# A fused embedding, attention and FFN kernel: V projection inside the key-group slots, moved loads, and four up banks

### What does this kernel compute?

```python
h = rmsnorm(concat(unigram[ids], ngram[hash2], ngram[hash3]) @ W + b) * norm_w
# attention: 32 query heads, 8 key/value heads, head width 16
xn = layernorm(h)
q, k, v = xn @ wq.T, xn @ wk.T, xn @ wv.T          # q and k get rotary tables
attn = softmax(causal(q @ k.T * 16 ** -0.5))
h = h + (attn @ v) @ wo.T
# FFN: 512 -> 2048 -> 512; quant(x) rounds each row to 8 bits, weights are ternary
xn = layernorm(h)
g = sigmoid(quant(xn) @ quant_w(w_gate).T)
u = quant(xn) @ quant_w(w_up).T
out = h + quant(g * u) @ quant_w(w_down).T
```

### Which lines change?

In the attention, V of sequence `i + 1` is no longer projected inside `project`, into bank 5, but in slots 0 and 1 behind the scores, half in each, into bank 7; ACT copies it out in slot 2 instead of between the copies of Q and K. ACT's layer norm of `i + 2` moves from slots 4 and 6 to between the copies of the projection, and the load of the next `h` from the end of SP's iteration to its head. The first 128 columns of the keys are written a second time into the scratch, so that each part of the stack `K` is loaded by one transfer and not two. The FFN's gate and up weights are loaded in four pieces in iterations 0 to 3, and not in two ahead of iteration 0; the fixed rows of the second stack are loaded a little earlier. In the FFN the gate has two banks and the up product four, with semaphores of their own; PE's gate product waits for the tanh that frees its bank, and its up product for the same block of the tile before.

```diff
@@ attention, SP
-                    dst = pq_d[c, :, :, t0:t0 + n, :] if u < NU - 1 else pk_d[c]
-                    sp.dma_start(dst.rearrange("a p t n -> p a (t n)"),
-                                 parts[:, :, t0:t0 + n, :].rearrange("p a t n -> p a (t n)")).then_inc(parts_out, 16)
+                    src = parts[:, :, t0:t0 + n, :].rearrange("p a t n -> p a (t n)")
+                    dst = pq_d[c, :, :, t0 * S:(t0 + n) * S] if u < NU - 1 else pk_d[c, :, :, 0:S]
+                    sp.dma_start(dst.rearrange("a p n -> p a n"), src).then_inc(parts_out, 16)
+                sp.dma_start(pk_d[c, :, :, S:KCOLS].rearrange("a p n -> p a n"), src[:, :, 0:P]).then_inc(parts_out, 16)
...
-                    sp.dma_start(K[rows, c, half, 0:S], k[a]).then_inc(stack_in[c][b], 16)
-                    sp.dma_start(K[rows, c, half, S:KCOLS], k[a, :, :, 0:P]).then_inc(stack_in[c][b], 16)
+                    sp.dma_start(K[r * HD:(r + 1) * HD, c, half, :], k[a]).then_inc(stack_in[c][b], 16)
+            def gate_and_up(i):
+                w, k = (wgq, wuq)[i // 2], slice(i % 2 * KD // 2, (i % 2 + 1) * KD // 2)
+                rows = wq_d[i * D // 2:(i + 1) * D // 2, :]
+                sp.dma_start(w[:, k, :], rows.rearrange("(k p) n -> p k n", p=P)).then_inc(gu_in, 16)
@@ start
                 load_h(2)
+                fixed_rows(1)
                 out_parts(0, 0)
                 in_stacks(0, 0, 0)
                 in_stacks(0, 0, 1)
-                fixed_rows(1)
-                for n, w in enumerate((wgq, wuq)):
-                    sp.dma_start(w[:, :, :], wq_d[n * D:(n + 1) * D, :].rearrange("(k p) n -> p k n", p=P)).then_inc(gu_in, 16)
@@ it
+                if has(i, 0, B - 3):
+                    sp.wait_ge(xn_set, QT * (i + 3))
+                    load_h(i + 3)
                 if has(i, 2, B + 2):
                     sp.wait_ge(stored[c], 16 * n)
...
-                if has(i, 0, B - 3):
-                    sp.wait_ge(xn_set, QT * (i + 3))
-                    load_h(i + 3)
+                if isinstance(i, int) and i < 4:
+                    gate_and_up(i)
@@ attention, ACT
-                    if u == NU - 1:
-                        act.wait_ge(proj_ps, (NU + 1) * i + NU)
-                        ...
-                        act.activation(vst[...], bank(TB + 2), ACT.Copy).then_inc(vst_set, 1)
+                    if u < QT and has(i, 1, B - 1):
+                        normed(i + 1, u)
+            def raw_values(i):
+                act.wait_ge(v_ps, i + 1)
+                if not (isinstance(i, int) and i == 0):
+                    act.wait_ge(v_set, 2 * i)
+                act.activation(vst[...], bank(VB + 1), ACT.Copy).then_inc(vst_set, 1)
@@ slots
-                    if has(i, 0, B - 2) and g in (4, 6):
-                        normed(i + 2, (g - 4) // 2)
+                    if has(i, 0, B - 1) and g == 2:
+                        raw_values(i + 1)
@@ attention, PE
-                    if u == NU - 1:
-                        project_values()
+            def project_values(i, q):
+                if q == 0:
+                    if has(i, 1, B):
+                        pe.wait_ge(vst_set, i)
+                    if has(i, 3, B):
+                        pe.wait_ge(den_set, 4 * (i - 3) + 4 + 2)
+                (the 4 + 4 matmuls of one q as before, into bank VB + 1)
@@ slots
                     if has(i, 0, B):
                         scores(i, c, n, g)
+                    if has(i, 0, B - 1) and g < QT:
+                        project_values(i + 1, g)
@@ FFN, PE
-                pe.wait_ge(hh_set, NFF * t + n + 1)
-                for b, w in ((GB, wgq), (UB, wuq)):
-                    for k in range(KD):
-                        m = pe.matmul(psA[:, b + n % 2, :], xq[:, u, k, :], w[:, k, n * D:(n + 1) * D], ...)
-                m.then_inc(gu_ps, 1)
+                first = isinstance(t, int) and t == 0
+                if not (first and n < 2):
+                    pe.wait_ge(th_set, NFF * t + n + 1 - 2)
+                for k in range(KD):
+                    m = pe.matmul(psG[:, n % 2, :], xq[:, u, k, :], wgq[:, k, n * D:(n + 1) * D], ...)
+                m.then_inc(gate_ps, 1)
+                if not first:
+                    pe.wait_ge(hh_set, NFF * (t - 1) + n + 1)
+                for k in range(KD):
+                    m = pe.matmul(psU[:, n, :], xq[:, u, k, :], wuq[:, k, n * D:(n + 1) * D], ...)
+                m.then_inc(up_ps, 1)
@@ FFN, ACT and DVE
-                        act.wait_ge(gu_ps, NFF * t + n + 1)
-                        act.wait_ge(hh_set, NFF * t + n + 1)
-                        act.activation(th[:, n % 2, :], psA[:, GB + n % 2, :], ACT.Tanh,
+                        act.wait_ge(gate_ps, NFF * t + n + 1)
+                        if not (isinstance(t, int) and t == 0):
+                            act.wait_ge(hh_set, NFF * (t - 1) + n + 1)
+                        act.activation(th[:, n, :], psG[:, n % 2, :], ACT.Tanh,
...
-                dve.scalar_tensor_tensor(hh[...], th[:, n % 2, :], 1.0, psA[:, UB + n % 2, :], ALU.add, ALU.mult)
+                dve.wait_ge(up_ps, NFF * t + n + 1)
+                dve.scalar_tensor_tensor(hh[...], th[:, n, :], 1.0, psU[:, n, :], ALU.add, ALU.mult)
```

More of the change, by code:

```diff
@@ L498, in attend_stage @@
         xn_set, xT_ps, xhi_set, xlo_set = (sem(n) for n in ("a_xn_set", "a_xT_ps", "a_xhi_set", "a_xlo_set"))
-        proj_ps, qe_set, vst_set, v_set = sem("a_proj_ps"), sem("a_qe_set"), sem("a_vst_set"), sem("a_v_set")
+        proj_ps, v_ps, qe_set, vst_set, v_set = sem("a_proj_ps"), sem("a_v_ps"), sem("a_qe_set"), sem("a_vst_set"), sem("a_v_set")
         r_in = [sem("a_r_in0"), sem("a_r_in1")]
@@ L562, in out_parts @@
                     sp.wait_ge(p2_set, NU * i + u + 1)
-                    dst = pq_d[c, :, :, t0:t0 + n, :] if u < NU - 1 else pk_d[c]
-                    sp.dma_start(dst.rearrange("a p t n -> p a (t n)"),
-                                 parts[:, :, t0:t0 + n, :].rearrange("p a t n -> p a (t n)")).then_inc(parts_out, 16)
+                    src = parts[:, :, t0:t0 + n, :].rearrange("p a t n -> p a (t n)")
+                    dst = pq_d[c, :, :, t0 * S:(t0 + n) * S] if u < NU - 1 else pk_d[c, :, :, 0:S]
+                    sp.dma_start(dst.rearrange("a p n -> p a n"), src).then_inc(parts_out, 16)
+                sp.dma_start(pk_d[c, :, :, S:KCOLS].rearrange("a p n -> p a n"), src[:, :, 0:P]).then_inc(parts_out, 16)
             def in_stacks(i, c, b):
                 if b == 0:
-                    sp.wait_ge(parts_out, 16 * NU * (i + 1))
+                    sp.wait_ge(parts_out, 16 * (NU + 1) * (i + 1))
                 half = slice(b * G // 2, (b + 1) * G // 2)
                 heads = slice(b * NH // 2, (b + 1) * NH // 2)
-                q = pq_d[c].rearrange("a (g d) t n -> a d g (t n)", d=HD)[:, :, half, :]
-                k = pk_d[c].rearrange("a (g d) t n -> a d g (t n)", d=HD)[:, :, half, :]
+                q, k = (d[c].rearrange("a (g d) n -> a d g n", d=HD)[:, :, half, :] for d in (pq_d, pk_d))
                 sp.dma_start(Q[KROWS:KROWS + MROWS, c, heads, :], zero_d).then_inc(stack_in[c][b], 16)
@@ L578, in in_stacks @@
                 for r, a in enumerate(K_PART):
-                    rows = slice(r * HD, (r + 1) * HD)
-                    sp.dma_start(K[rows, c, half, 0:S], k[a]).then_inc(stack_in[c][b], 16)
-                    sp.dma_start(K[rows, c, half, S:KCOLS], k[a, :, :, 0:P]).then_inc(stack_in[c][b], 16)
+                    sp.dma_start(K[r * HD:(r + 1) * HD, c, half, :], k[a]).then_inc(stack_in[c][b], 16)
             def fixed_rows(c):
@@ L624, in _ @@
             schedule(sp, it, start, B - 5)
-            sp.wait_ge(gu_in, 32)
+            sp.wait_ge(gu_in, 64)
             for c in range(2):
@@ L721, in project @@
                 for u, (t0, n) in enumerate(UNIT):
-                    if u == NU - 1:
-                        act.wait_ge(proj_ps, (NU + 1) * i + NU)
[L724 to L728, removed]
+                    act.wait_ge(proj_ps, NU * i + u + 1)
                     act.activation(qe[:, t0:t0 + n, :].rearrange("p t s -> p (t s)"),
                                    bank(SB + u)[:, 0:n * S], ACT.Copy).then_inc(qe_set, 1)
+                    if u < QT and has(i, 1, B - 1):
[4 more added lines that the diff above has]
+                    act.wait_ge(v_set, 2 * i)
+                act.activation(vst[:, :, :, :, :].rearrange("p q a g d -> p (q a g d)"), bank(VB + 1), ACT.Copy)\
+                    .then_inc(vst_set, 1)
             def part(i, u, k):
@@ L735, in part @@
                 if u == 0 and k == 0 and not (isinstance(i, int) and i == 0):
-                    act.wait_ge(parts_out, 16 * NU * i)
+                    act.wait_ge(parts_out, 16 * (NU + 1) * i)
                 act.activation(parts[:, k, t0:t0 + n, :], ro[:, t0:t0 + n, :], ACT.Copy).then_inc((p0_set, p1_set)[k], 1)
@@ L800, in start @@
                 project(0)
+                raw_values(0)
```

(69 more changed lines are left out.)

### What does the profiler show before the change?

The page is one execution under the profiler, slowest core; times in us unless marked ns, Lnnn a source line. Parts: engine busy times, 40 slices in busy tenths (PEclk is TensorE's granted clock), DMA queues, the critical chain, the costliest instruction groups (busy, mean ns, idle before and its releaser), DMA issues. The chain is left out here.

```text
span 1405.0 us, 25653 instructions
## 1 busy us (share of the span) xinstructions
PE 1244.3 (89%) x8288; PEld 816.3 (58%) x8288; DVE 1025.2 (73%) x1964; ACT 717.9 (51%) x1058; POOL 535.5 (38%) x685
## 2 busy tenths in 40 slices
PE   5999999997676899999999999988659999999997
PEld 4887877886653666666666666654223444444442
DVE  4566575674555888888888888887457888888884
ACT  3524224232325666666566566654426666666664
POOL 6443332510435776677666666773300000000000
PEclk9999999998768999999999999998879999999998
DMA  7657665524466666677766666664144555555553
GB/s 242 238 106 250 131 214 144 154 101 148 95 190 109 119 130 133 128 138 137 137 119 120 126 128 128 128 119 79 49 133 117 130 130 133 146 124 131 134 131 83
DMA packets 202858, 190.83 MB, mean 136 GB/s; under 512 B 114140, under 2 KB 148060, under 8 KB 201110
## 3 DMA queue, kind: packets, MB, share of 16 engines
q1 hardware_dynamic: 192282, 161.96, 49.2%
q0 software_dynamic: 7680, 25.17, 7.5%
q10 hardware_dynamic: 2832, 2.89, 1.0%
HBM read 121.00 MB, written 47.19 MB: 120 GB/s over the span
## 5 line engine op out<-in xcount | busy, mean ns | idle before, releaser
L743 ACT ACTIVATE stage<-a_ps 128x1536 f32<-128x1536 f32 x128 | 186.2, 1455 | 59.2 <-PE a_ps L920 59.2
L655 POOL TENSOR_SCALAR_AFFINE_SELECT stage<-stage 128x512 f32<-128x512 f32 x256 | 158.5, 643 | 64.1 <-ACT stage L743 59.3
L1026 DVE TENSOR_REDUCE a_mx<-a_ps 128x4 f32<-128x1024 f32 x128 | 155.5, 1215 | 3.7 <-PE a_ps L902 3.6
L1327 PE MATMUL f_psA<-wgq,f_xq 128*128 128x512 bf16 x512 | 133.7, 384 | 24.6 <-DMA f_xq<-f_xb 12.6
L1023 DVE TENSOR_REDUCE a_mx<-a_ps 128x4 f32<-128x512 f32 x128 | 88.1, 688 | 66.7 <-PE a_ps L896 66.5
L1306 ACT ACTIVATE f_th<-f_psA,f_sc 128x512 f32<-128x512 f32 x128 | 87.1, 680 | 93.2 <-PE f_psA L1327 93.0
L1327 PE MATMUL f_psA<-wuq,f_xq 128*128 128x512 bf16 x512 | 133.1, 383 | 0.0
L1383 DVE SCALAR_TENSOR_TENSOR f_hh<-f_th,f_psA 128x512 f32<-128x512 f32 x128 | 87.5, 683 | 54.6 <-ACT f_th L1306 52.7
L1339 PE MATMUL f_psD<-f_wdq,f_hq 128*128 128x512 bf16 x512 | 118.8, 386 | 6.4 <-DMA f_hq<-f_hs 6.2
L918 PE MATMUL a_ps<-a_Q,a_K 99*128 99x512 bf16 x256 | 81.4, 401 | 42.1 <-ACT stage L743 38.7
L256 PE MATMUL e_psY<-e_whi,e_xhi 128*128 128x512 f32 x384 | 106.8, 400 | 10.0 <-DVE e_xlo L369 10.0
(11 more groups left out here) (154 smaller groups left out, 2677.5 us busy)
## 6 DMA issues: line engine op xcount, KB each, us to landing
a_Q<-pq_scratch SPq DMA_DIRECT2D x192, 128.0 KB
e_raw<-in_w_ffn SPq DMA_DIRECT2D x12, 1024.0 KB, 8.1
pq_scratch<-a_parts SPq DMA_DIRECT2D x32, 384.0 KB, 2.6
h_scratch<-e_h SPq DMA_DIRECT2D x32, 256.0 KB, 2.2
hb<-h_scratch SPq DMA_DIRECT2D x16, 512.0 KB, 4.1
stage<-h_scratch SPq DMA_DIRECT2D x16, 512.0 KB, 5.2
h_scratch<-stage SPq DMA_DIRECT2D x16, 512.0 KB, 4.8
f_hb<-h_scratch SPq DMA_DIRECT2D x32, 256.0 KB, 2.8
```

Of the source, the lines that this page charges most:

```text
L655: pool.affine_select(out=v, in_=v, compare_op=ALU.is_ge, fill=0.0, base=0, pattern=[[0, REP], [1, P]], channel_multiplier=-1).then_inc(cau ...
L743: act.activation(PR[:, g % 3, :], bank(TB, 3), ACT.Exp, scale=HD ** -0.5).then_inc(exp_set, 1)
L1026: dve.reduce_max(mx[:, 1, REP * g:REP * (g + 1)], bank(SB + 1, 2).rearrange("p (h k) -> p h k", h=REP), axis=AX.X)\
L1327: m = pe.matmul(psA[:, b + n % 2, :], xq[:, u, k, :], w[:, k, n * D:(n + 1) * D], start=(k == 0), stop=(k == KD - 1))
```

### How long did it take before?

| what | value |
| --- | --- |
| time, median of 3 (lowest, highest) | 1402.95 us (1402.25, 1408.72) |
| the profiled execution's own time, its span | 1406.71 us, 1405.0 us |
| busy over the span: PE, DVE, ACT, POOL | 1244.3, 1025.2, 717.9, 535.5 us |
| steady attention, 550 to 900 us: PE, DVE, ACT, POOL busy | 329.12, 303.40, 221.83, 249.92 us of 350 |
| attention start, 350 to 420 us: PE busy | 45.90 us of 70 |
| steady FFN, 1080 to 1280 us: PE (888 matmuls), DVE, ACT busy | 195.07, 166.75, 131.68 us of 200 |
| steady FFN, starts of two gate/up groups of four matmuls with no wait between | 1102.43 and 1103.29 us |
| steady FFN, PE's weight loads at the gate product waiting for DVE's `hh`, 1080 to 1280 us | 17.3 us in 28 waits |
| granted PE clock, steady attention and steady FFN | 0.99, 1.00 |

### What happened to the run time?

Change in run time: -3.3%.

The kernel after takes 1358.57 us (median of 4, 1356.48 to 1361.97) against 1403.77 us (median of 4, 1402.25 to 1408.72): a ratio of 0.9674, 95% interval 0.9642 to 0.9706. The profiled execution took 1359.39 us, its span is 1357.7 us.

A forecast was written before the change was run, and what follows sets the result against it. The prediction took PE to bound the kernel in the steady attention and FFN. It summed 20 us (V projection), 12 us (start and first sequence) and 11 us (FFN) to 43 us, so 1360 us, range 1343 to 1382.

The forecast's parts named there:

- V projection: Attention slots 0 and 1: V's 1.78 us of PE per iteration fits into waits for ACT; up to 25 us, 20 counted.
- this give-back: Attention: POOL's rotary work awaits the Q copy and reaches the first causal mask barely in time; 20 counted of 25 us.
- Start of the attention: Weights behind the stacks and half the K transfers to issue remove most of PE's 12.63 us wait for K: 10 us.
- First sequence: Attention's first sequence: the same moves of weights and K transfers give 2 us more.
- FFN: FFN: PE's gate waits for a bank DVE frees, 14 us over 32 tiles; nearly all goes, 11 us counted.
- the four up banks: FFN: four up banks, with the gate bank freed by the tanh, remove nearly all of 14 us of waits; 11 counted.
- The other side: POOL and DVE set slot length, layer norms delay scores by up to 1.6 us per iteration: 1410 us; slower given 0.02.

### Why was the prediction right, and where its steps were not?

The kernel was forecast at 1360 us, 43 us faster, in the range 1343 to 1382; it takes 1358.57 us, 45.2 us faster, and the two traces differ by 47.3 us. The main causes of the outcome are three. The V projection, moved from ahead of the eight slots into two of them, makes most of 20.2 us in the running attention: put back alone, that stretch is 14.2 us longer. An earlier place of two small transfers, the fixed rows of the second stack, makes 12.2 of the 14.0 us at the attention's start when it alone is added to the kernel before. And separate semaphores for gate and up product, with a gate bank that the tanh frees, make 13.0 us in the FFN; which of these two makes how much was not tried. That the sum comes so near is in part luck: two of its terms hold something that the forecast did not have.

**V projection.** The forecast was that its 1.78 us of PE per iteration fit into two waits of 0.96 us for the exponentials, up to 25 us, of which 20 were counted. The mechanism holds: with V alone put back ahead of the slots the whole attention was 17.4 us longer (3.2 us of it at its start) and the waits of up to 1.0 us were back. The size per iteration is less than 1.78 us: the iteration fell from 36.93 to 35.67 us, 1.26 us, of which 1.06 us are V's and 0.20 us come from the moved layer norm copies and load of `h` (put back together, 35.87 us). So 0.7 us of V's 1.78 us come back. The forecast put this give-back on POOL. The trace shows DVE in its place: DVE still adds up rotary parts when the first scores are ready, its maxima come later, and PE waits 0.73 us for them in slot 1. The slots start 1.8 us earlier in the iteration, DVE's sum does not. A kernel with DVE's two steps exchanged wasn't tried. That the sum came to 20.2 us all the same is luck in part: three iterations before lasted 1.4 us longer, 4.2 us together, at a granted clock of 0.96 (see the last section).

**Start of the attention.** The forecast gave 10 us, since the stores stood in the queue behind 4 MB of FFN weights and half of the K transfers would go. The size is near, 14.0 us; the cause as told is wrong in its main part. With the weights alone put back, PE did not wait (the start took 35.6 us against 34.7 us), nor did the doubled K transfers cost more (35.1 us), and both together took 35.6 us. The failed step is that the forecast left out the third move there, the fixed rows of the second stack, which are issued 38 us earlier (354.66 instead of 392.69 us). In the kernel before, with nothing but these rows loaded earlier, the start fell from 48.65 to 36.45 us and the kernel from 1412.3 to 1396.9 us; with rows, weights and K transfers put back in the kernel after, it rose from 34.7 to 51.8 us. The 29 rows of K, 174 KB, run on one DMA engine, as far as the rates tell: in the kernel before, for 7 us the 16 engines together moved some 23 GB/s, one sixteenth of the 370 GB/s just before, and 174 KB at 23 GB/s are 7.6 us, an estimate. The stores issued behind them landed at 421.2 us, when that stretch ended. With the rows alone moved, the rate of 23 GB/s is gone from this stretch; in the kernel after such a stretch of some 27 GB/s stands at 358 to 369 us, ahead of the first stores (369.56 us), where nothing is queued behind it. Whether the second of the two transfers, the 26 rows of Q, has a part was not tried. Put back alone in the kernel after, the rows cost nothing (34.6 us), because the stacks are loaded early enough to hide it: loads that begin up to 4 us after ACT's third input copy cost 1 to 2 us at most, at 14 to 15 us they cost 12 to 17.

The Trainium skill, DMA: Bandwidth & Descriptors, section "Why a DMA increments its semaphore by 16 and not by 1", says that a transfer is split over the largest number of engines, up to 16, that divides the slowest dimension of both sides. By that rule 29 rows go to one engine, and the trace agrees with its single engine's 23 GB/s.

**First sequence.** The 2 us counted for it did not come: 406.71 us before, 406.66 us after. PE waits 9.3 us for K instead of 8.9 us, although the last K load of the first half is issued at 381.2 us or before instead of 384.0 us. Which transfer it waits for is open.

**FFN.** The forecast was 14 us of waits at PE's gate product, nearly all of which would go, with 11 counted. It was 13.0 us, and 1.6 us of it stand at its start, where the first tanh comes 12.1 us after the last statistics instead of 13.7 us. The step that credited the four up banks failed: with two up banks, but the semaphores of their own and the gate bank freed by the tanh, the FFN took 363.9 us against 363.5 us. The up product may wait for DVE's work of two blocks before: its weight loads then wait as long as the gate's (9.7 us in 200), but PE itself stands idle for 0.8 us of them, against 4.7 us at the gate's wait for DVE in the kernel before. In the kernel after PE runs 198 of 200 us, and the waits of about 0.5 us per tile are nearly all covered by the product before.

**The other side.** That POOL and DVE would set the length of the slots and cost more than the rest gives did not happen. DVE does set slot 1, for 0.8 us per iteration.

### What carries over to other kernels?

Before crediting a gain at a queue to the largest transfer in it, look at the rate at the end of the stretch: here one sixteenth of the full rate meant that one engine was left, and the transfer to move was one of 29 rows and 174 KB, not the 4 MB. Several delays ahead of one deadline can cost next to nothing one by one. The fixed rows cost nothing when put back alone, and 12.2 us in the kernel before: try an edit alone on the kernel before as well as undone in the kernel after. And to free a two-bank pipeline, let each product wait for its own reader with its own semaphore before giving it more banks.

### What did the runs show that was not expected?

PE's clock fell in the middle of a well-filled attention. In the kernel before, granted clock and busy times in three stretches of one long iteration (from the windows view: stretch, us, then busy us of PE, its weight loads, DVE, ACT and POOL, granted clock, DMA share, GB/s):

```profile
693.00:697.60 4.60, 2.73 (x22) 1.46 (x20) 4.25 (x7) 3.77 (x5) 3.90 (x4) 1.00 0.68 126
697.70:700.90 3.20, 3.20 (x24) 1.39 (x25) 1.51 (x2) 2.26 (x4) 3.20 (x5) 0.53 0.95 361
702.00:706.00 4.00, 4.00 (x53) 2.23 (x51) 3.44 (x6) 3.71 (x5) 3.00 (x5) 1.00 0.00 0
```

In slots 0 and 1, with their two waits of 0.96 us, PE is busy 2.73 of 4.60 us; right after, it runs some 3 us at about half of full speed, the lower level of 1.2 GHz, and the iteration lasts 38.34 us instead of 36.93 us. The same stretches of the iteration before (656.07 to 663.97 us) have the same 2.73 us busy of 4.60 us, and the clock stays at 1.00 behind them. So the waits alone do not decide it. Iterations of 38.15 to 38.35 us came three times before, twice with the rows alone moved and once with V put back, all three kernels with V ahead of the slots. The eight kernels that keep V in the slots show none past their fourth sequence, in one profiled execution each. It looks as if filling the waits also kept the clock, which is not shown. The three iterations are 4.2 us of this outcome; why some fall and most don't is open.

The Trainium skill, TensorE: Matmul & The Clock Gate, section "A second HAM failure mode: psum-queue depth-cycling", tells of short idle times between groups of matmuls that make the clock swing between its two levels; this trace agrees in the iteration shown, with 0.53 in a stretch of 3.2 us behind two waits of 0.96 us, and not in the one before it, with 1.00 behind the same waits.
